# Attention over a dense adjacency: which source tiles get their lower bound on ScalarE, and an engine order written for eight tiles

### Which function is being tuned?

```python
qk = x @ qk_w.T + qk_b
v = x @ v_w.T + v_b
scores = jnp.sum(qk[dst] * qk[src], axis=-1) / math.sqrt(v.shape[-1])
scores = jnp.clip(scores, -5.0, 5.0)
seg_max = jax.ops.segment_max(scores, dst, num_segments=n)
e = jnp.exp(scores - seg_max[dst])
seg_sum = jax.ops.segment_sum(e, dst, num_segments=n)
attn = e / seg_sum[dst]
out = jax.ops.segment_sum(attn[:, None] * v[src], dst, num_segments=n)
```

### What was edited?

Of every eight source tiles (an octet), tiles 3, 5 and 7 are direct and five are low; before, tiles 3 and 7 were direct and six low. The last tile, 48, stays direct. The semaphore counts are taken from lists of the tiles. The orders of ScalarE and VectorE are written out for eight tiles: in the second four, ScalarE goes low 4, direct 5, late 4, low 6, direct 7, late 6 (before: low 4, low 5, late 4, low 6, late 5, direct 7, late 6), and VectorE goes weigh 4, clip 5, join 2, weigh 5, weigh 6, clip 7, join 4, weigh 7 (before: weigh 4, join 2, weigh 5, clip 7, weigh 6, join 4, weigh 7). The copy of the last group's sums out of PSUM (`evacuate`) stands after late 4 of the group's first octet, before after late 6. `finish` is called behind weigh 21, before behind weigh 23.

```diff
@@ -1413,7 +1413,10 @@
     END = NT - 1
     AHEAD = 64
     PAIRS = NT // 2
-    LOWS = END // Q * (Q - 1)
+    OCT = 2 * Q
+    direct_tiles = [c for c in range(NT) if c % OCT in (3, 5, 7) or c == END]
+    low_tiles = [c for c in range(NT) if c not in direct_tiles]
+    LOWS, DIRECTS = len(low_tiles), len(direct_tiles)
     LOW, HIGH = float(np.exp(-5.0)), float(np.exp(5.0))
 
     s_set, s_ask = k.sem("at_set"), [k.sem(f"at_ask{j}") for j in range(2)]
@@ -1447,13 +1450,22 @@
 
             return g * NT + (c + 1 + AHEAD)
 
+        def before(c):
+
+            return c - 4 if c >= 4 else c - 5 if c else -1
+
+        def done_of(tiles, g, c):
+
+            done = sum(1 for t in tiles if t <= c) if c >= 0 else sum(1 for t in tiles if t <= c + NT) - len(tiles)
+            return g * len(tiles) + (done + FREE)
+
         def lows_of(g, c):
 
-            return g * LOWS + ((c // Q * (Q - 1) + c % Q if c >= 0 else c + 1) + 1 + FREE)
-
-        def directs_of(g, q):
-
-            return g * NQD + (q + 1 + FREE)
+            return done_of(low_tiles, g, c)
+
+        def directs_of(g, c):
+
+            return done_of(direct_tiles, g, c)
 
         def sums_of(g, pair):
 
@@ -1497,12 +1509,10 @@
 
             def scores(g, j, tiles, odd):
                 for c in range(*quads[j]):
-                    if c % Q == Q - 1:
-                        pe.wait_ge(s_exp, directs_of(g, c // Q - 1 if c >= Q else -2))
-                    elif c == 0:
-                        pe.wait_ge(s_exp, directs_of(g, -1))
+                    if before(c) % NT in direct_tiles:
+                        pe.wait_ge(s_exp, directs_of(g, before(c)))
                     else:
-                        pe.wait_ge(s_low, lows_of(g, c - Q))
+                        pe.wait_ge(s_low, lows_of(g, before(c)))
                     rows = slice(c % 2 * D, c % 2 * D + D)
                     pe.matmul(sps[c % 4][:, 0:tiles * P], keys[rows, c, :],
                               ask[rows, odd, 0:tiles, :].rearrange("p a n -> p (a n)"),
@@ -1599,7 +1609,7 @@
 
             def group(g, tiles, first=False):
                 w = tiles * P
-                for c in range(0, END, Q):
+                for c in range(0, END, OCT):
                     low(g, c, w)
                     low(g, c + 1, w)
                     late(g, c, w)
@@ -1607,8 +1617,14 @@
                     late(g, c + 1, w)
                     direct(g, c + 3, w)
                     late(g, c + 2, w)
-                    if c == Q and not first:
+                    low(g, c + 4, w)
+                    direct(g, c + 5, w)
+                    late(g, c + 4, w)
+                    if c == 0 and not first:
                         evacuate(g - 1, GT)
+                    low(g, c + 6, w)
+                    direct(g, c + 7, w)
+                    late(g, c + 6, w)
                 direct(g, END, w)
 
             group(0, GT, True)
@@ -1631,12 +1647,11 @@
 
             def clip(g, c, w):
                 e = ex[:, ex_slot(c), 0:w]
-                dve.wait_ge(s_exp, directs_of(g, c // Q))
+                dve.wait_ge(s_exp, directs_of(g, c))
                 dve.tensor_scalar(e, e, HIGH, LOW, ALU.min, ALU.max).then_inc(s_clip, 1)
 
             def weigh(g, c, tiles):
                 p = c // PIECE
-                whole = c % Q == Q - 1 or c == END
                 view = lambda s: s.rearrange("p (a d) -> p a d", d=P)
                 w = view(wt[:, wt_slot(c), 0:tiles * P])
                 e = view(ex[:, ex_slot(c), 0:tiles * P])
@@ -1644,8 +1659,8 @@
                 if c % PIECE == 0:
                     dve.wait_ge(s_in[p % SLOTS_IN], g * (16 if p == 3 else 32) + 16 * (1 + p // 4))
                 dve.wait_ge(s_quad, quads_of(g, c // Q - 2) if 8 <= c < END else quads_of(g, c // Q - 3) if c < 8 else quads_of(g, -1))
-                if whole:
-                    dve.wait_ge(s_clip, g * NQD + (c // Q + 1))
+                if c in direct_tiles:
+                    dve.wait_ge(s_clip, directs_of(g, c) - FREE)
                     dve.tensor_tensor(w, e, a, ALU.mult).then_inc(s_weight, 1)
                 else:
                     dve.wait_ge(s_late, lows_of(g, c) - FREE)
@@ -1675,8 +1690,16 @@
                     weigh(g, c + 2, tiles)
                     join(g, c, tiles * P)
                     weigh(g, c + 3, tiles)
-                    if c == 5 * Q and not first:
+                    weigh(g, c + 4, tiles)
+                    clip(g, c + 5, tiles * P)
+                    join(g, c + 2, tiles * P)
+                    weigh(g, c + 5, tiles)
+                    if c == 2 * OCT and not first:
                         finish(g - 1, GT)
+                    weigh(g, c + 6, tiles)
+                    clip(g, c + 7, tiles * P)
+                    join(g, c + 4, tiles * P)
+                    weigh(g, c + 7, tiles)
                 clip(g, END, tiles * P)
                 join(g, END - 2, tiles * P)
                 weigh(g, END, tiles)
```

### What did one profiled run look like?

How to read it: one execution, slowest core, us unless ns; L and a number is a source line. 1 busy time by engine, 2 the same in 40 slices (tenths; PEclk the granted TensorE clock), 3 DMA queues, 4 the chain that set the end, 5 groups by cost and what they waited for, 6 DMA issues and landing times. The chain is left out here.

```text
span 6197.8 us, 174976 instructions
## 1 busy us (share of the span) xinstructions
PE 5419.5 (87%) x41160; PEld 3792.7 (61%) x41161; DVE 4216.4 (68%) x13190; ACT 2627.1 (42%) x5415; POOL 3086.6 (50%) x3217
## 2 busy tenths in 40 slices
PE   0599999999999976999999999999587899995988
PEld 0466666666666654666666666666486433334978
DVE  5677777777777776777777777777623788885131
ACT  0244444444444433444444444444201688882000
POOL 0477777777777745777777777777200000000000
PEclk9899999999999988999999999999898999997999
DMA  1344444444444424444444444444193232323957
GB/s 49 80 107 107 109 108 109 109 109 99 107 107 110 109 60 103 108 110 110 109 108 109 108 104 104 109 109 108 31 361 147 89 118 98 125 97 117 382 227 304
DMA packets 708086, 771.68 MB, mean 125 GB/s; under 512 B 376370, under 2 KB 629401, under 8 KB 682913
## 3 DMA queue, kind: packets, MB, share of 16 engines
q1 hardware_dynamic: 586115, 586.92, 31.4%
q0 software_dynamic: 102400, 105.06, 9.3%
q10 hardware_dynamic: 19488, 78.68, 3.3%
HBM read 678.16 MB, written 88.81 MB: 124 GB/s over the span
## 5 line engine op out<-in xcount | busy, mean ns | idle before, releaser
L707 POOL DMA_INDIRECT gat_rows<-rows_scr,gat_idx x3200 | 3074.2, 961 | 1227.4 <-issue 1019.6
L853 ACT ACTIVATE gat_weightsT<-gat_tps 128x512 f32<-128x512 f32 x800 | 478.1, 598 | 1153.7 <-PE gat_tps L967 1132.5
L839 ACT ACTIVATE gat_weights<-gat_masked,gat_newtop 128x512 f32<-128x512 f32 x800 | 577.3, 722 | 868.8 <-DVE gat_newtop L807 656.2
L754 DVE TENSOR_SCALAR adj_hot_key<-adj_iota_key,adj_winbase,adj_key 128x392 bf16<-128x392 int16 x2416 | 945.0, 391 | 0.0
L957 PE MATMUL gat_sps<-gat_relu,gat_att 128*128 128x256 f32 x3200 | 908.2, 406 | 0.0
L915 PE MATMUL gat_counts<-adj_hot_key,adj_hot_lo 128*128 128x392 bf16 x2416 | 723.0, 334 | 150.7 <-DVE adj_hot_key L754 53.7
L753 DVE TENSOR_SCALAR adj_hot_lo<-adj_iota_lo,adj_low 128x128 bf16<-128x128 int16 x2416 | 669.2, 277 | 214.7 <-issue 186.2
L974 PE MATMUL gat_aps<-gat_rows,gat_weightsT 128*128 128x65 f32 x6400 | 803.3, 268 | 0.0
L974 PEld LDWEIGHTS gat_aps<-gat_rows,gat_weightsT 128*128 128x128 f32 x6400 | 777.6, 192 | 0.0
L942 PE MATMUL gat_mps<-gat_ea,gat_we 128*128 128x256 f32 x1600 | 525.2, 410 | 148.9 <-DMA gat_xr<-xr_scr 96.3
L957 PEld LDWEIGHTS gat_sps<-gat_relu,gat_att 128*128 128x128 f32 x3200 | 543.9, 189 | 179.7 <-issue 137.7
(11 more groups left out here) (338 smaller groups left out, 6825.8 us busy)
## 6 DMA issues: line engine op xcount, KB each, us to landing
gcn_sum_adj<-adj_scr SPq DMA_DIRECT2D x98, 1568.0 KB, 8.5
gat_dstb<-dst_scr SPq DMA_DIRECT2D x800, 128.0 KB
gat_ea<-in_ea SPq DMA_DIRECT2D x800, 128.0 KB
gin_sum_adj<-adj_scr SPq DMA_DIRECT2D x49, 1568.0 KB, 8.3
adj_scr<-adj_tiles ACTq DMA_DIRECT2D x48, 1568.0 KB
at_adj<-adj_scr SPq DMA_DIRECT2D x84, 896.0 KB
gat_rows<-rows_scr,gat_idx POOLq DMA_INDIRECT x3200
gat_xr<-xr_scr SPq DMA_DIRECT2D x1600, 24.0 KB
```

The lines of the kernel that those rows point to most:

```text
L707: pool.indirect_dma_start(rows[:, u, c, 0:ROW], None, rows_d, bass.IndirectOffsetOnAxis(ap=idx[:, u, c:c + 1], axis=0)).then_inc(s_g[u], 16)
L754: dve.tensor_scalar(plan.hot_key[:, slot, :], plan.iota_key[:], plan.winbase[:, bass.ds(w, 1)], plan.key[:, bass.ds(c, 1)], ALU.add, ALU.i ...
L839: act.activation(wts[:, j, :], masked[:, j, :], ACT.Exp, bias=newtop[:, j:j + 1], scale=-1.0)
```

### How fast was the old version?

| what | value |
|---|---|
| time, median of 3 runs | 6201.49 us (6189.82 to 6209.66) |
| profiled execution: its time, its span | 6199.58 us, 6197.8 us |
| attention, first exponential to last clip | 4856.6 to 5597.6 us |
| a full group, by the period of its repeated order | 59.0 us |
| in 59 us of a group: TensorE, VectorE, ScalarE busy | 58.46, 49.55, 50.85 us |
| granted TensorE clock in it | 1.00 of full speed |
| low tile on ScalarE: Relu, then Exp | 0.694 and 0.733 us |
| direct tile on ScalarE; its clip on VectorE | 0.606 us; 0.42 us |
| from a clip's start to VectorE's next start (5201.82 to 5202.16 us) | 0.34 us |

### What happened to the run time?

| | median, us | range, us | runs |
|---|---|---|---|
| before | 6194.02 | 6189.77 to 6238.45 | 16 |
| changed | 6219.62 | 6200.12 to 6226.56 | 16 |

The account below looks back on a forecast made before the run. TensorE was taken to bound the attention, held up by a loop through VectorE and ScalarE. Adding 1.0 us and crediting 0.7 us gave +0.3 us in each of 12 groups, about +4 us: 6205 us, between 6188 and 6222.

Parts of the forecast that it names:

- the turn of the group: Between groups: earlier PSUM copy removes 0.54 us, mostly given back; ScalarE starts about 0.6 us sooner; 0.7 us credited.
- The bound: In the attention: TensorE bounds; a loop through VectorE and ScalarE sets an octet's 9.1 us, delaying odd quads' last scores.
- The clip: VectorE, between weigh 4 and weigh 5: adds 0.34 us in each of three octets, 1.0 us a group.
- The rival, that room on ScalarE removes the hold-ups: Odd quads: four 0.5 us hold-ups a group vanish, 25 us saved, 6176 us; faster by over 0.3% got 0.14.

Follow-up runs that it names:

- the 0.82 and 0.84 kernels: Changed kernel with `finish` put back behind weigh 23, 6200.73 us; changed kernel with the clip of tile 5 ahead of weigh 4, 6199.58 us.

### Why was the prediction right, and where its sum was too small?

**The outcome and its cause.** The kernel became slower by 0.28% [0.14%, 0.41%], about 17 us, and the traces put 13.1 us of it into the attention, 11.1 us of these into ten full groups of destination tiles, with 1.10 us each (59.47 to 60.57). The cause is two pieces of VectorE work set where a loop through all three engines runs: the new clip of tile 5 (1.00 us a group) and `finish`, the normalising of the last group (0.71 us), against 0.54 us saved at the turn of the group. (The two overlap a little, 1.63 us together; less 0.53 us of gain that is the 1.10 us.) Shown by moving them alone: with the clip moved ahead of the weighing of tile 4 a group took 59.57 us instead of 60.57, with `finish` moved back 59.86, with both 58.94, and then the kernel was faster than before (ratio 0.9984, interval [0.9972, 0.9997]). The work itself was still all there.

The forecast was 6205 us, between 6188 and 6222, and within 0.3% of the kernel before with a chance of 0.71; 6219.62 us and 0.28% lie inside both, but near the upper edge. The sum had +4 us where the ratio says +17, so the width of the range carried it, and that the change stayed under 0.3% is in part luck: the interval reaches to 0.41%.

**The bound: right.** The prediction had TensorE held up for the last tile of each odd quad, by a loop: TensorE's denominators release VectorE's first weighing of a quad, its second weighing frees the slot for ScalarE's second Relu, ScalarE's direct tile frees the bank for the last scores. In the kernel before, moving just one pair addition (`join`, 0.60 us) out of that loop made a group 0.69 us shorter (59.47 to 58.78), with the same instructions. The Trainium skill, Perfetto Trace Analysis, section Identifying Performance Opportunities, advises to find the gaps on the most-contended engine and what releases them; here the gaps on TensorE were only 4 us of a group, and the thing to change stood two engines further back, on one that was busy for 49.88 of 59.47 us.

**The clip: right in place and size.** Three quads with 0.34 us each were forecast, 1.0 us a group; moving the clip took off 0.33 us in each of three. The clip is also short: 0.42 us against 0.68 us for a `tensor_tensor` such as a `join`. The Trainium skill, VectorE: DVE Perf Modes, section The perf-mode tier table, puts `tensor_scalar` on fp32 in SBUF one speed tier above `tensor_tensor`, and the trace agrees with these two durations.

**`finish`: left out, the step that made the sum too small.** The sum had only the clip and the turn of the group, 0.3 us a group, about 4 us in all. The change also called `finish` between the weighings of tiles 21 and 22 instead of behind that of tile 23. There it delays the weighing of tile 22 by 0.95 us, and ScalarE's third read of the next quad waits for that weighing; behind tile 23 it had cost nothing that showed, since the quad it stood in took no longer than the last odd quad (both 2.44 us). With `finish` put back alone a group took 59.86 us instead of 60.57: 0.71 us in each of the 11 full groups that run it, near 8 us. The term could be had from the diff and the trace before, where the same 0.95 us lie between the start of `finish` and the next weighing.

**The turn of the group: about right in size and cause.** 0.7 us was credited, 0.54 us came. The prediction had two parts: the earlier copy of the sums out of PSUM removes a 0.54 us wait but most of that comes back in later reads, and ScalarE starts the next quad about 0.6 us sooner. The second part is what came. The first was worth nothing or less: with the copy put back late in the changed kernel a group took 60.41 us, a little less than 60.57, and in the kernel before the early copy alone changed 59.47 to 59.54. What saved time was ScalarE's second quad of the octet, lighter (a tile with one Exp instead of Relu and Exp) and in a new order: 0.6 to 0.7 us at this one place, where ScalarE also has to fit in the copy. Whether the lighter work or the order did it was not tried.

**The rival, that room on ScalarE removes the hold-ups: no.** It would have saved 2.1 us a group, 25 us in all. ScalarE's busy time fell from 51.32 to 47.97 us a group, but outside the turn only 0.10 us (quad 8) came of it; otherwise ScalarE waited longer: 0.89 us instead of about 0.55 for the scores ahead of an octet's first Relu. The relief fell in the odd quad, behind which ScalarE waits for TensorE.

What stays open: the times say 17 us and the traces 13 us. The interval of the times holds both, and the part ahead of the attention, where the code is the same, differed by up to 23 us between the traces, so one trace of each kernel can't tell where the other 4 us lie. The clock does not make the 17 us: at the same mean granted clock of 0.966 the changed kernel's runs averaged 6205.0 us, and those of the kernel before, from the later rounds, 6187.5; at 0.962 it was 6226.3 and 6207.6.

### What carries over to other kernels?

When three engines pass tiles through small rings of buffers, the order inside an engine can count for more than its busy share, as it did here: write down the loop that sets the period (who releases whom), and keep every instruction that nobody in the loop waits for, a clip for later, a pair sum, the clean-up of the last group, behind the instruction that the loop waits for or in front of the wait where the engine is idle. A call moved along with a rewritten order is part of the change and needs its own term in the sum. Relief for an engine is worth only what it shortens where that engine ends a wait: here 3.35 us less of ScalarE's work brought 0.6 to 0.7 us at the turn and 0.1 us elsewhere.

### What did the runs show of the hardware?

Successive vector instructions of 512 fp32 columns started 0.60 us apart though each is recorded with 0.68 us, and a clip of 0.42 us added 0.33 us to the loop; ScalarE's 0.69 us Relu was followed after 0.57 us. Sums along such a chain are to be made from start to start. The granted clock was 0.82, 0.84 and 0.85 in the last, small group of three of the eight traces and 1.00 in the other five. Where it was 0.82 that group took 24.0 us, against 21.4 us in the changed kernel at 1.00. In one trace two full groups ran at 0.97 and took 60.93 and 60.95 us instead of 59.54. The kernel with both moves, which joins the edits of the 0.82 and 0.84 kernels, kept 1.00; what brought the lower clock on is open.
